# The expert gate's logits computed in four column groups of the array and summed by the product that turns them

## The chip, the core and the metric

One NeuronCore of a Trainium2 chip runs the whole program in one launch. The metric is the device time of one execution in microseconds (us), lower is better. The engines are TensorE (PE, with PEld for its weight loads), VectorE (DVE), ScalarE (ACT), GpSimd (POOL) and SyncE (SP), which here only issues DMAs. Each runs its own list of instructions in order, and semaphores tie them together.

## What is computed

Sixteen sequences of 512 tokens with 512 features pass a gated cross-attention (16 heads of 32) and then a mixture of 8 experts, of which each token takes 2:

```python
x = x + tanh(g_xattn) * xattn(layernorm(x), ctx, ctx, ...)
# the gate of the experts, on n = layernorm(x), [N, 512]; gate_w is [8, 512]
scores = softmax(n @ gate_w.T, axis=-1)
top_scores, sel = top_k(scores, 2)
# each token's two experts: silu(n @ w1[e]) * (n @ w3[e]) @ w2[e], weighed by top_scores
x = x + tanh(g_ffn) * sum_of_the_two
```

The change touches only `n @ gate_w.T`: per sequence a product of [512 tokens x 512 features] with [512 features x 8 experts].

## The kernel before

The program has three parts, one after the other. `project_qkv` makes Q, K and V. `attend_and_route` does the attention, the output projection, the second layernorm and the routing. `run_experts` gathers the tokens and runs the experts. The change is in the second part alone.

`attend_and_route` has no scheduler: every engine's function calls `slot(b, h)` for each sequence b and head h, and a slot has four steps kb = 0 to 3, one for each block of 128 keys or queries. A step is numbered 4h + kb, 0 to 63 in a sequence. In a step PE makes four products of 512 columns: the scores for the maxima (`smax_ps`, L928, head h), two for the weighted values (`pv_ps`, L941 and L942, head h-3), and the scores once more, transposed (`st_ps`, L950, head h-2). DVE reduces `smax_ps` to maxima (L760); PE may be two steps ahead of it, since `smax_ps` has two buffers. ACT makes the exponential of `st_ps` twice (L692, L693), POOL or DVE subtracts the two (`p_lo`, L499). In step 1 of each slot PE turns the maxima (L954) and DVE writes them into a row (L767). In heads with h % 4 of 0 or 1 DVE has reciprocals (L782) in steps 0 and 1.

The work of the sequence before, b-1, is strewn into these steps by tables of step numbers (L511 to L519): the output projection and residual from step 27 on, the layernorm at 44 to 46, four turns of the normalised tokens through `work_ps` at 48 to 51 (PE L994, ACT L721, which writes `x2t`), then the gate. `gate_logits` (L997) is called at steps 52, 54, 56 and 58: each call is one fp32 product of a [128 x 8] block of the gate's weights `gw` with a [128 x 512] block of `x2t`, and the four add up in partitions 0 to 7 of `work_ps`. At step 59 DVE copies these to `logits_t` (L797), at 60 PE turns them to [128 tokens x 8] four times (`turn_logits`, L1007), at 61 DVE has `route_scores`, at 62 ACT the exponential (L711), and at 63 DVE has `route_mask` (L866 to L888), 18 small instructions. The maxima of the next sequence's step 0 stand behind these on DVE. b = 0 and b = 1 are written out, b = 2 to 15 are a loop on each engine, and b = 16 is a tail that holds no attention of its own, only what is left of sequence 15. So 16 sequences pass the gate: 15 of them between steps of attention, the last in the tail.

At the start of this part SP issues six loads of constants (L538 to L541), which all count into `const_loaded`; ACT, DVE and PE wait for 96 (six times 16). The stacks of Q and K follow (L549), and then the first V block (L553).

Of the kernel before, what the change touches and what calls it, by code (L numbers as in the profile page):

```python
# [18 lines left out]
ALU = mybir.AluOpType  # L19
# [3 lines left out]
P = 128  # L23
# [304 lines left out]
def attend_and_route(nc, x, q_parts, k_parts, v_raw, wo_t, bv, bo, gates, gate_w_t, consts, x1_rows, rows, counts,  # L328
# [23 lines left out]
    with ExitStack() as ctx:  # L352
# [9 lines left out]
        gw = sb("gw", [P, KT, E])  # L362
# [39 lines left out]
        logits_t = sb("logits_t", [E, S])  # L402
# [16 lines left out]
        const_loaded = sem("const_loaded")  # L419
        const_ready = sem("const_ready")  # L420
# [95 lines left out]
        LOGITS_AT = [divmod(52 + 2 * k, KB) for k in range(KT)]  # L516
# [20 lines left out]
        def _(sp):  # L537
            for dst, src in ((wo_raw[:], wo_t.rearrange("(k p) n -> p k n", p=P)),  # L538
                             (gw[:], gate_w_t.rearrange("(k p) e -> p k e", p=P)),
                             (cst[:], consts), (gate_raw[:], gates), (bv_sb[:], bv), (bo_sb[:], bo)):  # L540
                sp.dma_start(dst, src).then_inc(const_loaded, 16)  # L541

# [81 lines left out]
        def _(pool):  # L624
            pool.memset(neg_half[:], -0.5).then_inc(const_ready, 1)
# [51 lines left out]
        def _(act):  # L677
            act.wait_ge(const_loaded, 96)
# [47 lines left out]
        def _(dve):  # L726
            dve.wait_ge(gate_ready, 2)
            dve.wait_ge(const_loaded, 96)
            dve.tensor_tensor(wo_lo[:], wo_raw[:], f32(wo_hi[:]), ALU.subtract).then_inc(bias_ps_ready, 1)
            dve.tensor_copy(tri[:], tri_f).then_inc(bias_ps_ready, 1)  # L730
            dve.memset(ones_bf[:], 1.0).then_inc(bias_ps_ready, 1)
            dve.memset(ones_f[:], 1.0).then_inc(bias_ps_ready, 1)
# [18 lines left out]
            def slot(b, h):  # L751
                first, tail = isinstance(b, int) and b == 0, isinstance(b, int) and b >= B
                u, c = H * b + h, b - 1
                for kb in range(KB):
# [31 lines left out]
                    if not first:  # L786
# [7 lines left out]
                        if (h, kb) == TAKE_LOGITS_AT:  # L794
                            dve.wait_ge(gated, b + 1)
                            at_least(dve, logits_turned, c)
                            dve.tensor_copy(logits_t[:], work_ps[0:E, :]).then_inc(logits_t_ready, 1)  # L797
# [112 lines left out]
        def _(pe):  # L910
            pe.wait_ge(const_loaded, 96)
# [6 lines left out]
            def slot(b, h):  # L918
                first, tail = isinstance(b, int) and b == 0, isinstance(b, int) and b >= B
                u, c = H * b + h, b - 1  # L920
                for kb in range(KB):
# [33 lines left out]
                    if not first:  # L955
# [5 lines left out]
                        if (h, kb) in LOGITS_AT:  # L961
                            gate_logits(b, LOGITS_AT.index((h, kb)))
# [34 lines left out]
            def gate_logits(b, k):  # L997
                if k == 0:
                    pe.wait_ge(x2t_ready, KT * b)
                last = pe.matmul(work_ps[0:E, :], gw[:, k, :], x2t[:, k, :], start=(k == 0), stop=(k == KT - 1))  # L1000
                if k == KT - 1:
                    last.then_inc(gated, 1)

            def turn_logits(b):
                pe.wait_ge(logits_t_ready, b)
                for t in range(TT):
                    last = pe.matmul(work_ps[:, t * E:t * E + E], logits_t[:, t * P:t * P + P], cst[0:E, 0:E], start=True, stop=True)  # L1007
# [415 lines left out]
```

## Time and profile before

| | us |
|---|---|
| median of 2 runs (lowest 5148.05, highest 5150.67) | 5149.36 |
| span of the profiled execution | 5148.3 |
| PE busy in it | 4579.8 (89%) |
| DVE busy | 2782.6 (54%) |
| ACT busy | 2098.6 (41%) |
| POOL busy | 1769.8 (34%) |

All times in the trace are us from the first instruction, from one execution. An instruction's own length comes behind its start; PE's matmuls are pipelined, so the pace of PE is read from the distance of starts, not from lengths. A wait is told in square brackets, with the instruction that ended it. `PEclk` is the share of full speed that TensorE's clock was granted: 1.0 is 2.4 GHz and 0.5 is 1.2 GHz. The profile has one fp32 product as two weight loads and two matmuls, so that a call of `gate_logits` stands as x2.

### The profile page before, as it was taken

What the parts mean: (1) busy time and instruction counts of PE and PEld (TensorE: products, weight loads), DVE (VectorE), ACT (ScalarE), POOL (GpSimd) and SP (SyncE); (2) the same over time, 40 slices, a digit from 0 to 9 for tenths busy, and PEclk for the clock granted to TensorE, in tenths of its full rate; (3) what the DMA queues carried; (4) which work ended last, traced back from release to release, by engine and by line L of the source; (5) the groups of instructions that cost most, each with busy time, mean ns of one, the idle gap of its engine ahead of it and who ended that gap; (6) DMA issues with size and microseconds to landing.
All of it is one profiled execution on the core that took longest, in us unless ns stands there. A gap on an engine that the chain in (4) does not pass through costs nothing. (4 is left out here: it accounts for less than half of the span.)

```text
span 5148.3 us, 78092 instructions
## 1 busy us (share of the span) xinstructions
PE 4579.8 (89%) x25610; PEld 3787.7 (74%) x25611; DVE 2782.6 (54%) x4666; ACT 2098.6 (41%) x4112; POOL 1769.8 (34%) x1342
## 2 busy tenths in 40 slices
PE   8999788777777777777767999999999999999999
PEld 7878555555555555555536999999999999999998
DVE  5455498888888888888853232232323223232322
ACT  2222186666666666666632232232323223232322
POOL 0000187666666666666642010020201001020100
PEclk9999898888888888888878999999999999999999
DMA  6666643333333333333314121121311212121111
GB/s 202 214 197 210 185 118 113 115 115 115 115 114 115 115 115 115 115 115 114 97 64 139 33 78 33 33 80 31 86 33 50 61 37 75 35 82 31 30 33 29
DMA packets 277419, 487.14 MB, mean 95 GB/s; under 512 B 52807, under 2 KB 69575, under 8 KB 277320
## 3 DMA queue, kind: packets, MB, share of 16 engines
q1 hardware_dynamic: 234280, 365.08, 24.4%
q0 software_dynamic: 43040, 121.13, 8.9%
q14 instruction: 85, 0.70, 0.1%
q8 instruction: 14, 0.23, 0.0%
HBM read 259.45 MB, written 176.29 MB: 85 GB/s over the span
## 5 line engine op out<-in xcount | busy, mean ns | idle before, releaser
L1339 PE MATMUL up_ps<-xt_hi,up_hi 128*128 128x256 f32 x4416 | 1237.6, 280 | 5.5 <-DVE up_lo L1281 5.5
L1341 PE MATMUL up_ps<-xt_lo,up_hi 128*128 128x256 f32 x4416 | 1233.5, 279 | 0.0
L1340 PE MATMUL up_ps<-xt_hi,up_lo 128*128 128x256 f32 x4416 | 1233.1, 279 | 0.0
L499 POOL TENSOR_TENSOR p_lo<-p_full,p_hi 128x512 fp32r<-128x512 f32 x768 | 997.9, 1312 | 574.6 <-ACT p_hi L693 572.2
L692 ACT ACTIVATE p_full<-st_ps 128x512 f32<-128x512 f32 x1024 | 620.1, 606 | 718.1 <-PE st_ps L950 714.4
L1179 POOL DMA_INDIRECT out_dram<-y,id_u x138 | 214.2, 1553 | 2029.4 <-DVE y L1290 1990.6
L928 PE MATMUL smax_ps<-kst,qst 96*128 96x512 f32 x1024 | 514.9, 504 | 367.8 <-DVE m_cols L760 364.3
L1300 DVE TENSOR_TENSOR h_raw<-gated_half,up_ps 128x256 f32<-128x256 f32 x552 | 232.4, 421 | 1122.6 <-ACT gated_half L1240 1122.4
L1339 PEld LDWEIGHTS up_ps<-xt_hi,up_hi 128*128 128x128 f32 x4416 | 829.9, 188 | 9.1 <-issue 5.9
L1341 PEld LDWEIGHTS up_ps<-xt_lo,up_hi 128*128 128x128 f32 x4416 | 831.2, 188 | 0.0
L1340 PEld LDWEIGHTS up_ps<-xt_hi,up_lo 128*128 128x128 f32 x4416 | 827.2, 187 | 3.2
L760 DVE TENSOR_REDUCE m_cols<-smax_ps 128x1 f32<-128x512 f32 x1024 | 684.1, 679 | 237.8 <-PE smax_ps L928 163.3
L928 PEld LDWEIGHTS smax_ps<-kst,qst 96*128 96x128 f32 x1024 | 220.9, 216 | 576.5 <-DVE m_cols L760 509.9
L693 ACT ACTIVATE p_hi<-st_ps 128x512 fp32r<-128x512 f32 x1024 | 619.2, 605 | 0.0
L1240 ACT ACTIVATE gated_half<-up_ps 128x256 f32<-128x256 f32 x552 | 211.5, 383 | 946.8 <-PE up_ps L1341 945.7
L941 PE MATMUL pv_ps<-p_hi,v 128*128 128x512 f32 x1024 | 460.9, 450 | 18.8 <-POOL p_lo L499 9.4
L950 PE MATMUL st_ps<-qst,kst 100*128 100x512 f32 x1024 | 453.0, 442 | 8.4 <-ACT p_hi L693 6.7
L942 PE MATMUL pv_ps<-p_lo,v 128*128 128x512 f32 x1024 | 448.5, 438 | 0.0
L1353 PE MATMUL down_ps<-down_hi,h_hi 128*128 128x512 f32 x1104 | 441.1, 400 | 0.0
L1355 PE MATMUL down_ps<-down_lo,h_hi 128*128 128x512 f32 x1104 | 435.2, 394 | 0.0
L1354 PE MATMUL down_ps<-down_hi,h_lo 128*128 128x512 f32 x1104 | 435.1, 394 | 0.0
L1240 ACT ACT_TABLE_LOAD x69 | 88.5, 1283 | 775.1 <-PE up_ps L1341 775.0
(179 smaller groups left out, 7105.8 us busy)
## 6 DMA issues: line engine op xcount, KB each, us to landing
xg<-rows SPq DMA_DIRECT2D x70, 512.0 KB, 4.0
qst<-q_parts SPq DMA_DIRECT2D x128, 256.0 KB, 3.6
kst<-k_parts SPq DMA_DIRECT2D x128, 256.0 KB, 3.4
up_raw<-in_w_dram POOLq DMA_DIRECT2D x32, 1024.0 KB, 8.9
ctx_raw<-in_ctx_t_dram SPq DMA_DIRECT2D x16, 1024.0 KB, 6.7
x_tok<-in_x_dram SPq DMA_DIRECT2D x16, 1024.0 KB, 9.4
k_parts<-kst_hi SPq DMA_DIRECT2D x64, 256.0 KB, 6.2
k_parts<-kst_lo SPq DMA_DIRECT2D x64, 256.0 KB, 5.6
```

The costliest lines, as they stand in the source:

```text
L499: eng.tensor_tensor(p_lo[:, kb, :], p_full[:, kb, :], f32(p_hi[:, kb, :]), ALU.subtract).then_inc(p_lo_dve if kb in DVE_LO else p_lo_pool, 1)
L692: act.activation(p_full[:, kb, :], st_ps[:, kb % 2, :], ACT.Exp, scale=SCALE)
L693: act.activation(p_hi[:, kb, :], st_ps[:, kb % 2, :], ACT.Exp, scale=SCALE).then_inc(exp_done, 1)
L760: dve.tensor_reduce(m_cols[:, h % 2, kb:kb + 1], smax_ps[:, kb % 2, :], AX_X, ALU.max).then_inc(max_done, 1)
L928: pe.matmul(smax_ps[:, kb % 2, :], qst[0:SK, h, blk], kst[0:SK, h, :], start=True, stop=True).then_inc(smax_done, 1)
L941: pe.matmul(pv_ps[:, hy % 2, :], v_head, p_hi[:, kb, :], start=(kb == 0), stop=False)
L942: last = pe.matmul(pv_ps[:, hy % 2, :], v_head, p_lo[:, kb, :], start=False, stop=(kb == KB - 1))
L950: pe.matmul(st_ps[:, kb % 2, :], kst[0:SK + KB, hw, blk], qst[0:SK + KB, hw, :], start=True, stop=True).then_inc(st_done, 1)
L1339: pe.matmul(out, up_hi[:, w, k, cols], xt_hi[:, k, :], start=(k == 0), stop=False)
L1340: pe.matmul(out, up_lo[:, w, k, cols], xt_hi[:, k, :], start=False, stop=False)
L1341: last = pe.matmul(out, up_hi[:, w, k, cols], xt_lo[:, k, :], start=False, stop=(k == KT - 1))
L1353: pe.matmul(down_ps[:, t, :], h_hi[:, m, tok], down_hi[:, m, :], start=(m == 0), stop=False)
```

## The change

The weights `gw` become 32 columns wide for each block of features, columns 8 to 31 filled with zeros by a memset on POOL. The four products no longer add up in PSUM. Each writes 32 partitions of its own: block k goes to partitions 32k to 32k+31 of `work_ps`, which is column group k of the array. All four stand together at step 58. DVE copies all 128 partitions to `logits_t`, and the product that turns the logits takes `fold` in place of an 8 x 8 identity: `fold` is [128 x 8] with ones at (32k + e, e), so it sums the four partial products. `fold` is made at the start by a copy and three adds on DVE. The load of `gw` moves behind the five other constants, waits for the memset, and has its own semaphore, so that `const_loaded` is awaited at 80. Copy, scores, exponential and mask keep their steps 59 to 63.

```diff
--- before.py
+++ after.py
@@ -359,7 +359,9 @@
         wo_raw = sb("wo_raw", [P, KT, D])
         wo_hi = sb("wo_hi", [P, KT, D], F32R)
         wo_lo = sb("wo_lo", [P, KT, D], F32R)
-        gw = sb("gw", [P, KT, E])
+        GW = 32
+        gw = sb("gw", [P, KT, GW])
+        fold = sb("fold", [P, E])
         cst = sb("cst", [P, consts.shape[1]])
         ident = cst[:, 0:P]
         tri_f = cst[:, P:2 * P]
@@ -399,7 +401,7 @@
         neg_half = sb("neg_half2", [P, TT])
         xr = sb("xr", [P, TT, RW])
         x2t = wo_raw
-        logits_t = sb("logits_t", [E, S])
+        logits_t = sb("logits_t", [P, S])
         rt = sb("rt", [P, 12, TT, E])
         r4 = sb("r4", [P, 10, TT])
         mask = sb("mask", [P, TT, E], BF16)
@@ -417,6 +419,9 @@
         turn_ps = ps("turn_ps", [P, S])

         const_loaded = sem("const_loaded")
+        gw_zeroed = sem("gw_zeroed")
+        gw_loaded = sem("gw_loaded")
+        fold_steps = sem("fold_steps")
         const_ready = sem("const_ready")
         bias_ps_ready = sem("bias_ps_ready")
         smax_done = sem("smax_done")
@@ -513,7 +518,7 @@
         MOMENTS_AT, *NORM_AT = [divmod(44 + n, KB) for n in range(3)]
         TURN_AT = [divmod(48 + k, KB) for k in range(KT)]
         X2T_AT = [divmod(48 + k, KB) for k in range(KT)]
-        LOGITS_AT = [divmod(52 + 2 * k, KB) for k in range(KT)]
+        LOGITS_AT = divmod(58, KB)
         TAKE_LOGITS_AT, TURN_LOGITS_AT, SCORES_AT, EXP_AT, MASK_AT = [divmod(59 + n, KB) for n in range(5)]

         RANK_AT, SLOTS_AT = (0, 3), (1, 1)
@@ -536,9 +541,11 @@
         @block.sync
         def _(sp):
             for dst, src in ((wo_raw[:], wo_t.rearrange("(k p) n -> p k n", p=P)),
-                             (gw[:], gate_w_t.rearrange("(k p) e -> p k e", p=P)),
+
                              (cst[:], consts), (gate_raw[:], gates), (bv_sb[:], bv), (bo_sb[:], bo)):
                 sp.dma_start(dst, src).then_inc(const_loaded, 16)
+            sp.wait_ge(gw_zeroed, 1)
+            sp.dma_start(gw[:, :, 0:E], gate_w_t.rearrange("(k p) e -> p k e", p=P)).then_inc(gw_loaded, 16)

             def load_stacks(b, h):

@@ -622,6 +629,7 @@

         @block.gpsimd
         def _(pool):
+            pool.memset(gw[:], 0.0).then_inc(gw_zeroed, 1)
             pool.memset(neg_half[:], -0.5).then_inc(const_ready, 1)
             pool.memset(zero_rows, 0.0).then_inc(const_set, 1)

@@ -675,7 +683,7 @@

         @block.scalar
         def _(act):
-            act.wait_ge(const_loaded, 96)
+            act.wait_ge(const_loaded, 80)
             act.activation(wo_hi[:], wo_raw[:], ACT.Copy).then_inc(gate_ready, 1)
             act.activation(gate[:], gate_raw[:], ACT.Tanh).then_inc(gate_ready, 1)

@@ -725,10 +733,14 @@
         @block.vector
         def _(dve):
             dve.wait_ge(gate_ready, 2)
-            dve.wait_ge(const_loaded, 96)
+            dve.wait_ge(const_loaded, 80)
             dve.tensor_tensor(wo_lo[:], wo_raw[:], f32(wo_hi[:]), ALU.subtract).then_inc(bias_ps_ready, 1)
             dve.tensor_copy(tri[:], tri_f).then_inc(bias_ps_ready, 1)
             dve.memset(ones_bf[:], 1.0).then_inc(bias_ps_ready, 1)
+            dve.tensor_copy(fold[:], ident[:, 0:E]).then_inc(fold_steps, 1)
+            for k in range(1, KT):
+                dve.wait_ge(fold_steps, k)
+                dve.tensor_tensor(fold[:], fold[:], ident[:, k * GW:k * GW + E], ALU.add).then_inc(fold_steps, 1)
             dve.memset(ones_f[:], 1.0).then_inc(bias_ps_ready, 1)
             dve.tensor_copy(tok_id[:], cst[:, 2 * P + TT * E:2 * P + TT * E + TT]).then_inc(bias_ps_ready, 1)
             dve.tensor_copy(carry[:], cst[:, 2 * P + TT * E + TT:2 * P + TT * E + TT + E]).then_inc(bias_ps_ready, 1)
@@ -794,7 +806,7 @@
                         if (h, kb) == TAKE_LOGITS_AT:
                             dve.wait_ge(gated, b + 1)
                             at_least(dve, logits_turned, c)
-                            dve.tensor_copy(logits_t[:], work_ps[0:E, :]).then_inc(logits_t_ready, 1)
+                            dve.tensor_copy(logits_t[:], work_ps[:]).then_inc(logits_t_ready, 1)
                         if (h, kb) == SCORES_AT:
                             route_scores(b)
                         if (h, kb) == MASK_AT:
@@ -908,7 +920,7 @@

         @block.tensor
         def _(pe):
-            pe.wait_ge(const_loaded, 96)
+            pe.wait_ge(const_loaded, 80)
             pe.wait_ge(bias_ps_ready, 10 + KT)
             for k in range(KT):
                 pe.matmul(work_ps[:], bv_wide[:, k, :], wo_raw[:, k, :], start=(k == 0), stop=False)
@@ -958,8 +970,8 @@
                             out_projection(b, n // NG, n % NG)
                         if (h, kb) in TURN_AT:
                             turn_x2(b, TURN_AT.index((h, kb)))
-                        if (h, kb) in LOGITS_AT:
-                            gate_logits(b, LOGITS_AT.index((h, kb)))
+                        if (h, kb) == LOGITS_AT:
+                            gate_logits(b)
                         if (h, kb) == TURN_LOGITS_AT:
                             turn_logits(b)
                     if (h, kb) == RANK_AT and past_first(b):
@@ -994,17 +1006,19 @@
                     last = pe.transpose(work_ps[:, t * P:t * P + P], xr[:, t, k * P:k * P + P], ident)
                 last.then_inc(xn2_turned, 1)

-            def gate_logits(b, k):
-                if k == 0:
-                    pe.wait_ge(x2t_ready, KT * b)
-                last = pe.matmul(work_ps[0:E, :], gw[:, k, :], x2t[:, k, :], start=(k == 0), stop=(k == KT - 1))
-                if k == KT - 1:
-                    last.then_inc(gated, 1)
+            def gate_logits(b):
+                if isinstance(b, int) and b == 1:
+                    pe.wait_ge(gw_loaded, 16)
+                    pe.wait_ge(fold_steps, KT)
+                pe.wait_ge(x2t_ready, KT * b)
+                for k in range(KT):
+                    last = pe.matmul(work_ps[k * GW:k * GW + GW, :], gw[:, k, :], x2t[:, k, :], start=True, stop=True)
+                last.then_inc(gated, 1)

             def turn_logits(b):
                 pe.wait_ge(logits_t_ready, b)
                 for t in range(TT):
-                    last = pe.matmul(work_ps[:, t * E:t * E + E], logits_t[:, t * P:t * P + P], cst[0:E, 0:E], start=True, stop=True)
+                    last = pe.matmul(work_ps[:, t * E:t * E + E], logits_t[:, t * P:t * P + P], fold[:], start=True, stop=True)
                 last.then_inc(logits_turned, 1)

             def rank(b):
```

Three pieces show what moves. First PE at step 52 in the loop over b, before:

```order
1258 L928 MATMUL smax_ps<-kst,qst 128x512
1259 L495 ISA
1260 L941 MATMUL pv_ps<-p_hi,v_1 128x512
1261 L942 MATMUL pv_ps<-p_lo,v_1 128x512
1262 L950 MATMUL st_ps<-qst,kst 128x512
1263 L1000 MATMUL work_ps<-wo_raw,gw 8x512
1264 L928 MATMUL smax_ps<-kst,qst 128x512
```

And the same place after the change, where the products have the line numbers of the changed file (L940 is L928 of before, L962 is L950); `wo_raw` is the tile that holds `x2t`:

```order
1254 L479 ISA
1255 L940 MATMUL smax_ps<-kst,qst 128x512
1256 L500 ISA
1257 L953 MATMUL pv_ps<-p_hi,v_1 128x512
1258 L954 MATMUL pv_ps<-p_lo,v_1 128x512
1259 L962 MATMUL st_ps<-qst,kst 128x512
1260 L940 MATMUL smax_ps<-kst,qst 128x512
```

No product of the gate stands between `st_ps` of step 52 and `smax_ps` of step 53 any more; the same holds at steps 54 and 56. Then PE at steps 58 to 60, before:

```order
1300 L950 MATMUL st_ps<-qst,kst 128x512
1301 L1000 MATMUL work_ps<-wo_raw,gw 8x512
1302 L474 REGISTER_ALU
1303 L928 MATMUL smax_ps<-kst,qst 128x512
1304 L941 MATMUL pv_ps<-p_hi,v_1 128x512
1305 L942 MATMUL pv_ps<-p_lo,v_1 128x512
1306 L950 MATMUL st_ps<-qst,kst 128x512
```

After the change:

```order
1294 L962 MATMUL st_ps<-qst,kst 128x512
1295 L1015 MATMUL work_ps<-wo_raw,gw 32x512 x4
1296 L479 REGISTER_ALU
1297 L940 MATMUL smax_ps<-kst,qst 128x512
1298 L953 MATMUL pv_ps<-p_hi,v_1 128x512
1299 L954 MATMUL pv_ps<-p_lo,v_1 128x512
1300 L962 MATMUL st_ps<-qst,kst 128x512
```

One product of 8 columns has become four of 32 columns in a row; `smax_ps` of step 59 stands behind all four.

## Rows read from the trace of the kernel before

**Rows 1.** The page: the span in 40 slices, tenths busy, and granted clock.

```profile
PE   8999788777777777777767999999999999999999
DVE  5455498888888888888853232232323223232322
ACT  2222186666666666666632232232323223232322
PEclk9999898888888888888878999999999999999999
```

**Rows 2.** Windows of the three parts: us, busy by engine, clock, DMA share, GB/s.

```profile
601.00:2700.00 2099.00, 1608.01 (x5930) 1082.48 (x5930) 1736.15 (x2624) 1291.68 (x2482) 1418.15 (x1103) 0.85 0.38 113
```

**Rows 3.** Gate products and turns: ns min/median/max, first and last start.

```profile
L1000 PE MATMUL work_ps<-wo_raw,gw x128: 592/596/1061, 802.9 to 2688.9; 128*8 128x512 f32 x128
...
L1007 PE MATMUL work_ps<-cst,logits_t x112: 251/251/272, 940.1 to 2617.6; 8*128 8x8 f32 x112
```

**Rows 4.** Timeline of PE, one sequence in the loop, steps 52 to 60.

```profile
1961.46 0.40 PE L942 MATMUL pv_ps<-p_lo,v 128*128 128x512 f32 x1
1961.70 0.40 PE L950 MATMUL st_ps<-qst,kst 100*128 100x512 f32 x1
1962.03 1.02 PE L1000 MATMUL work_ps<-wo_raw,gw 128*8 128x512 f32 x2
1962.98 0.50 PE L928 MATMUL smax_ps<-kst,qst 96*128 96x512 f32 x1
...
1971.32 1.03 PE L1000 MATMUL work_ps<-wo_raw,gw 128*8 128x512 f32 x2
1972.27 0.50 PE L928 MATMUL smax_ps<-kst,qst 96*128 96x512 f32 x1
...
1974.34 1.05 PE L1007 MATMUL work_ps<-cst,logits_t 8*128 8x8 f32 x8
1975.32 0.50 PE L928 MATMUL smax_ps<-kst,qst 96*128 96x512 f32 x1
```

**Rows 5.** Timeline of DVE, the same steps.

```profile
1961.43 0.69 DVE L760 TENSOR_REDUCE m_cols<-smax_ps 128x1 f32<-128x512 f32 x1 [1.20 <-PE smax_ps L928]
1962.04 0.94 DVE L782 RECIPROCAL recip<-sums 128x128 f32<-128x128 f32 x1
1962.90 0.63 DVE L499 TENSOR_TENSOR p_lo<-p_full,p_hi 128x512 fp32r<-128x512 f32 x1
1963.52 0.69 DVE L760 TENSOR_REDUCE m_cols<-smax_ps 128x1 f32<-128x512 f32 x1
1964.34 0.68 DVE L767 SCALAR_TENSOR_TENSOR qst<-turn_ps,cst 4x512 fp32r<-4x512 f32 x1
1965.05 0.95 DVE L782 RECIPROCAL recip<-sums 128x128 f32<-128x128 f32 x1
1965.92 1.43 DVE L760 TENSOR_REDUCE m_cols<-smax_ps 128x1 f32<-128x512 f32 x2
...
1972.81 0.69 DVE L760 TENSOR_REDUCE m_cols<-smax_ps 128x1 f32<-128x512 f32 x1 [0.91 <-PE smax_ps L928]
```

**Rows 6.** Timeline of DVE and of PE around the mask, the same sequence.

```profile
1991.61 0.69 DVE L760 TENSOR_REDUCE m_cols<-smax_ps 128x1 f32<-128x512 f32 x1 [5.24 <-issue]
...
1992.36 0.80 PE L928 MATMUL smax_ps<-kst,qst 96*128 96x512 f32 x1 [11.65 <-DVE m_cols L760]
```

**Rows 7.** Timeline of ACT, steps 55 and 56.

```profile
1967.36 0.60 ACT L692 ACTIVATE p_full<-st_ps 128x512 f32<-128x512 f32 x1 [1.00 <-PE st_ps L950]
```

**Rows 8.** Timeline of the tail, all engines.

```profile
2684.38 0.14 PEld L1000 LDWEIGHTS work_ps<-wo_raw,gw 128*8 128x8 f32 x1 [0.72 <-issue]
2685.23 0.14 PEld L1000 LDWEIGHTS work_ps<-wo_raw,gw 128*8 128x8 f32 x1 [0.72 <-issue]
...
2689.53 0.68 DVE L797 COPY logits_t<-work_ps 8x512 f32<-8x512 f32 x1 [13.23 <-PE work_ps L1000]
```

**Rows 9.** Waits in the first 40 us of this part: us, times, longest.

```profile
ACT v L700 <- DMA v_in<-v_raw: 26.5, 1, 26.5
```

**Rows 10.** Windows of one sequence, columns as in rows 2.

```profile
1925.00:1945.00 20.00, 18.42 (x78) 13.57 (x76) 16.41 (x24) 13.32 (x27) 13.91 (x12) 1.00 0.40 118
1962.00:1972.30 10.30, 10.30 (x36) 4.74 (x35) 9.05 (x13) 7.95 (x16) 7.08 (x6) 1.00 0.16 41
1992.30:1998.00 5.70, 5.64 (x25) 3.90 (x26) 5.29 (x8) 2.62 (x5) 1.27 (x1) 0.50 0.00 0
```

## The prediction

> **What bounds the kernel now.** I read the page's 40 slices first: the second part of the program is the stretch where DVE shows 8 and PE 7, and in the third part PE shows 9 [rows 1]. The change touches only the second, 2099 us long, in which PE is busy 1608, DVE 1736, ACT 1292 and POOL 1418 us [rows 2]. No engine fills it, so who waits for whom has to be read step by step. The line's own rows come next. The gate's products are 128 matmul records: 16 sequences, four calls, two records a call [rows 3]. The turns of 14 sequences in a row start between 940.1 and about 2616.8 (the last record starts 0.8 us behind its group's first), so a sequence takes 1676.7 / 13 = 129.0 us [rows 3].
>
> The timeline then shows who sets the pace at the gate. From 1962 to 1972.3 PE is busy all 10.30 us at full clock [rows 10], and the others wait for it: DVE 0.91 us before the maximum of step 59 [rows 5], ACT 1.00 us at step 55 [rows 7]. Behind step 63 it turns round: DVE does its mask, idles 5.24 us, and PE has stood 11.65 us when the maxima come again [rows 6]. DVE's list is in order and its mask stands at step 63, so the mask, the stall and the next sequence all begin earlier by what PE gains up to step 59. The reader is to see that this is the only stretch that matters: a us gained here is a us of the sequence's 129, if no other engine holds DVE back.
>
> **What is taken out at steps 52, 54 and 56.** A product of the gate costs PE more than its own stream. The step's last product starts at 1961.70, the gate's at 1962.03, the next `smax_ps` at 1962.98 [rows 4]: 1.28 us, where 0.24 would lie between two starts (1961.46 to 1961.70, rows 4). One call is 1.04 us, three are 3.1 us per sequence.
>
> Not all of it arrives, since DVE is close behind. Its row of work from the maximum of step 52 to that of step 55, by the distances of starts [rows 5], is 0.61 maximum, 0.86 reciprocal, 0.62 `p_lo`, 0.61 maximum, 0.71 row of maxima, 0.87 reciprocal and 1.22 for two maxima: 5.50 us from 1961.43, so 1966.93. PE may start `smax_ps` of step 56 when the maximum of 54 is done, 1966.32, and of step 58 when that of 56 is done, 1967.54, or when its own steps 56 and 57 are over: 1966.35 + 2 x 0.94 + 0.10 for the turned maxima, 1968.3. Step 58's `st_ps` starts three products of 0.24 later, near 1969.1, and the gate's group 0.33 after that, near 1969.45. Before, it started at 1971.32 [rows 4]. So **1.85 us** of the 3.1 arrive at step 58, and DVE takes the rest. ACT has its exponentials in time: at step 55 it waits 1.00 us for PE [rows 7].
>
> **What is put in at step 58.** This is the unknown, and the trace of before has no two products that run beside each other. One call takes 0.95 us to the next `smax_ps` [rows 4]. In the tail, at half clock, the records of successive passes start 0.85 us apart [rows 8], so a pass is 0.43 us at full clock, two are 0.85, and 0.10 is left for leaving the narrow shape. Four calls have eight passes. Three outcomes bound the group:
>
> - All four side by side: 0.95 us.
> - Nothing side by side: 8 x 0.43 + 0.10 = 3.5 us.
> - Side by side, but started in the order of the program: each product is a pair of passes on one column group, and the second must wait for the first. The next group's first pass stands behind that second one and runs beside it. The eight passes then take five stages: 5 x 0.43 + 0.10 = **2.25 us**.
>
> I take the third. The records of a call stand in the trace as load, pass, load, pass, with the second pass 0.43 behind the first, and I see nothing that lets a later product overtake a waiting one.
>
> The Trainium skill says of this in "TensorE: Matmul & The Clock Gate", section "Part 3: Packing small matmuls", that matmuls in different column groups run at once (three of them 2.38 times as fast as one after the other) with a few ns between starts, and also that matmuls keep the program's order in start and end. By its span formula alone the group would be 0.97 us, an estimate from that page; by its rule of order it is the stagger above. No row here shows either yet.
>
> **Per sequence.** Gain 1.85 at the group's start, plus the old product's 0.95, less the group's 2.25: 0.55 us. The turn of the logits changes only in its number of rows. It stands 0.98 us before the next `smax_ps` [rows 4]; eight loads of 128 columns stay eight. It loses its change of shape, since its products now have the shape of their neighbours: at most the 0.10 us on either side. I take 0.1 and keep 0 and 0.2 for the range. The copy to `logits_t` reads 512 elements a partition as before, on more partitions; I take nothing, as the maximum, also 512 elements but on 128 partitions, takes the same (0.69 against 0.68 us, rows 5 and 8). Sum 0.65 us, 15 times: 9.8 us.
>
> **The tail.** There nothing stands between the calls and the clock is half: eight passes of 0.85 become five, 2.6 us less, all of it on the path, since DVE waits for it [rows 8].
>
> **The start.** POOL has a memset more, DVE four small instructions, near 1 us together by the length of the small ones there. I cost them at nothing: the first V block holds ACT, and through it the exponentials, until it has landed, 26.5 us of waiting [rows 9]. Without that cover it is 1 us, once. SP issues the same DMAs; the wait for the memset stands before the stacks' loads, but the memset is POOL's first instruction and SP has five others to issue first.
>
> **Sum.** 5148.3 - 9.8 - 2.6 = 5135.9 for the profiled execution, which lies 1.1 us under the median of the two runs: **5137 us**.
>
> **The rivals.**
>
> *All four at once.* Each sequence gains 1.85 + 0.1 us, the tail six passes, 5.1 us: 15 x 1.95 + 5.1 = 34 us, 5115 us. For it: the shapes are made for this. Against it: the pair of passes on one group, in order. Chance 0.22.
>
> *Nothing at once.* The group is 3.5 us, and the step loses 1.85 + 0.95 - 3.5 = -0.7 us, less 0.1 for the turn: 15 x 0.6 = 9 us more, 5158 us, slower than before though within 2%. It decides from a group longer than 2.8 us. What speaks for it is that everything is now in one place while DVE takes back 1.25 of the 3.1 us ahead of it; against it, that column groups have their own cells and PSUM partitions. Chance 0.20.
>
> *The gain is given back behind the mask.* PE comes back from its stall at half clock, 0.50 in the 5.7 us behind it [rows 10]. If it starts 0.65 us earlier and the clock does not come back earlier too, the half-clock stretch is longer, and part of the gain is lost: 5137 becomes up to 5149. I cannot exclude it. Chance 0.12.
>
> *The clock falls at the gate.* If PE, now waiting for DVE there, were granted half clock from step 52 to 62, each of the 10 steps would take 0.9 us more, 9 us per sequence and 135 us in all, 5284 us. Against it: from 1925 to 1945 PE is busy 18.42 of 20 us with gaps and keeps 1.00 [rows 10], and the new gaps at steps 53 to 57 are 1.25 us together. Chance 0.02.
>
> **How the numbers follow.** The stagger has 0.44, all at once 0.22, nothing at once 0.20, given back 0.12, the clock 0.02. The range runs from the first rival to the second, 5113 to 5160. The likeliest one's own range is 5130 to 5143. A measurement of this kernel can tell about 2% from no change, 103 us; only the last case is beyond it. Faster 0.01, within 2% 0.97, slower 0.02.
>
> **What would show it.** In the trace after: the group of eight records at step 58 and its distance to the next `smax_ps` (2.25, 0.95 or 3.5 us); within it, second passes beside the next first passes. The group's start, about 8.0 us behind the start of step 52's maximum, where the product of step 58 stood 9.9 us behind it (1971.32 less 1961.43). The distance of the turns from one sequence to the next, 128.3 in place of 129.0. The tail's group at 4.3 us. I am wrong if ACT or POOL turns out to hold steps 53 to 58, or if the group has starts in another order.

## The result, and the profile after

| | before | after |
|---|---|---|
| median of 2 runs, us | 5149.36 | 5104.98 |
| span of the profiled execution, us | 5148.3 | 5102.0 |

The ratio is 0.9913 (interval 0.9885 to 0.9942): 44 us faster, 0.9%. It lies below the range of 5113 to 5160 and beyond the rival "all four at once", which gave 5115. The direction and "within 2%" were right; the size was not.

The page of the changed kernel, slices and clock as in [rows 1], with DVE between them:

```profile
PE   8999787777777777777748999999999999999999
DVE  5454498888888888888843232232323223232322
PEclk9999898888888888888869999999999999999999
```

The picture is the one of before; only the second part ends earlier. The lines of the gate, and of the turn in the same 14 sequences as in [rows 3]:

```profile
L1015 PE MATMUL work_ps<-wo_raw,gw x128: 592/616/1062, 806.8 to 2641.1; 128*32 128x512 f32 x128
...
L1021 PE MATMUL work_ps<-fold,logits_t x112: 184/256/257, 932.1 to 2574.6; 128*128 128x8 f32 x112
```

A sequence takes (2574.6 - 0.7 - 932.1) / 13 = 126.3 us, where it took 129.0. PE at steps 58 to 60 of the same sequence as in [rows 4], start and length in us:

```profile
1939.20 0.39 PE L962 MATMUL st_ps<-qst,kst 100*128 100x512 f32 x1
1939.52 1.07 PE L1015 MATMUL work_ps<-wo_raw,gw 128*32 128x512 f32 x8
1940.52 0.50 PE L940 MATMUL smax_ps<-kst,qst 96*128 96x512 f32 x1
...
1942.49 0.97 PE L1021 MATMUL work_ps<-fold,logits_t 128*128 128x8 f32 x8
1943.32 0.47 PE L940 MATMUL smax_ps<-kst,qst 96*128 96x512 f32 x1
```

Eight records of the gate span 1.07 us, and 1.00 us from their first start the next `smax_ps` starts. One call of before, two records, took 0.95 [rows 4]. In the trace the first four of the eight start within 20 ns of one another, from 1939.521 to 1939.541, 6 to 7 ns apart, and the other four 0.45 us later, from 1939.975 to 1939.995. So all four products run at once, each of their two passes beside its like. Nothing is staggered. The turn took 0.98 us to the next product and now takes 0.83, both at full clock.

DVE from step 52 to 55, as in [rows 5]:

```profile
1931.43 0.69 DVE L772 TENSOR_REDUCE m_cols<-smax_ps 128x1 f32<-128x512 f32 x1 [1.19 <-PE smax_ps L940]
1932.04 0.94 DVE L794 RECIPROCAL recip<-sums 128x128 f32<-128x128 f32 x1
1932.89 0.63 DVE L504 TENSOR_TENSOR p_lo<-p_full,p_hi 128x512 fp32r<-128x512 f32 x1
1933.44 0.68 DVE L772 TENSOR_REDUCE m_cols<-smax_ps 128x1 f32<-128x512 f32 x1
1934.15 0.68 DVE L779 SCALAR_TENSOR_TENSOR qst<-turn_ps,cst 4x512 fp32r<-4x512 f32 x1
1934.86 0.95 DVE L794 RECIPROCAL recip<-sums 128x128 f32<-128x128 f32 x1
1935.73 1.92 DVE L772 TENSOR_REDUCE m_cols<-smax_ps 128x1 f32<-128x512 f32 x3
```

It runs without a gap, as the prediction's walk had it (and goes on so until 1943.83, where it waits 0.26 us for PE: in these steps DVE has taken over from PE as what sets the pace), and the group starts at 1939.52, 8.09 us behind the start of step 52's maximum; 8.0 was forecast and 9.9 was before.

For the comparisons below a sequence of the loop is cut into five stretches, each the mean over b = 2 to 14 of the profiled execution, between starts of named instructions: from the first maximum to `smax_ps` of step 52, from there to `smax_ps` of 59, to the first instruction of the mask, to its last, and to the next sequence's first maximum, which I call the return since the loop's branch lies in it.

| kernel | 1st to 52 | 52 to 59 | 59 to mask | mask | return | mean sequence |
|---|---|---|---|---|---|---|
| before | 98.53 | 11.38 | 6.64 | 7.29 | 5.34 | 128.81 |
| after | 98.27 | 9.60 | 6.37 | 7.39 | 4.72 | 125.99 |

(The stretches are measured over shifted ends, so their sum is 0.3 to 0.5 us above the mean sequence, which goes from one first `smax_ps` to the next.)

Of 46.3 us in the two spans, 13 sequences of the loop hold 13 x 2.82 = 36.7, the sequences 0, 1 and 15 hold 5.1, the tail 2.7, and 1.8 lie outside: 1.3 in the first part and 0.4 in the third, which the change does not touch, and 0.1 at the start of the second. The 2.82 us of a sequence are, by the table, 1.78 from step 52 to 59, 0.62 in the return, 0.27 from 59 to the mask and 0.26 in the first stretch, less 0.10 in the mask.

### The profile page after: what moved, and what is told of

The parts are those of the page before. It is cut to its first block and busy times, and to the rows that moved or that the text cites. A ratio compares the mean times of both kernels' runs of the same rounds, so it can differ in the third digit from the quotient of the medians.

```text
span 5102.0 us, 78098 instructions
## 1 busy us (share of the span) xinstructions
PE 4512.9 (88%) x25610; PEld 3777.1 (74%) x25611; DVE 2766.9 (54%) x4670; ACT 2092.2 (41%) x4112; POOL 1760.8 (35%) x1343
## 5 line engine op out<-in xcount | busy, mean ns | idle before, releaser
L940 PE MATMUL smax_ps<-kst,qst 96*128 96x512 f32 x1024 | 512.4, 501 | 398.6 <-DVE m_cols L772 394.7
L940 PEld LDWEIGHTS smax_ps<-kst,qst 96*128 96x128 f32 x1024 | 220.6, 215 | 576.9 <-DVE m_cols L772 514.5
L962 PE MATMUL st_ps<-qst,kst 100*128 100x512 f32 x1024 | 448.7, 438 | 8.4 <-ACT p_hi L701 6.7
```

The source lines that it names most:

```text
L940: pe.matmul(smax_ps[:, kb % 2, :], qst[0:SK, h, blk], kst[0:SK, h, :], start=True, stop=True).then_inc(smax_done, 1)
```

## The experiments

All times are medians, and ratios are to the kernel before on the same chip, in the same job. The kernel before gave medians of 5150.4 to 5153.8 there, and the changed kernel, run again, 5102.68.

**The column groups without running at once.** The changed kernel, its calls spread as before:

```diff
-        LOGITS_AT = divmod(58, KB)
+        LOGITS_AT = [divmod(52 + 2 * k, KB) for k in range(KT)]
...
-                for k in range(KT):
-                    last = pe.matmul(work_ps[k * GW:k * GW + GW, :], gw[:, k, :], x2t[:, k, :], start=True, stop=True)
+                last = pe.matmul(work_ps[k * GW:k * GW + GW, :], gw[:, k, :], x2t[:, k, :], start=True, stop=True)
```

> The changed kernel with its four products back at steps 52, 54, 56 and 58, each still in its own column group with the fold. Theory A (the gain is that the four products run at once and that PE leaves and enters the narrow shape once): each call costs 1.0 us to the next smax_ps as before, PE gains only the turn's 0.25 us, so step 52 to 59 takes 11.4 us as before and a sequence about 0.3 us less, 5 us in all. Theory B (part of the gain is the DVE's return at the end of the loop, which became 0.62 us shorter with the instructions added on DVE): that part stays here too, 13 times 0.6 is 8 us more; the kernel then stands near 5135. Without B near 5143.

Measured 5127.39, ratio 0.9953 (0.9937 to 0.997). Steps 52 to 59 took 11.48 us, as expected, yet the kernel was 25 us faster than before, more than either theory gave. The return was 4.71 us as in the changed kernel, and the stretch up to step 52 was 97.91.

A mean sequence was 127.49 us, 1.32 below the kernel before: 0.63 in the return, 0.62 in the stretch up to step 52 and 0.27 from 59 to the mask, less 0.10 each from 52 to 59 and in the mask. So about 24 us (ratio 0.9953) come without the products running at once in the loop; 3 of them lie in the tail, where the spread calls follow one another directly and do run at once. And what comes with it is the rest to 0.9913 (0.9907 when run again), 21 to 24 us. From step 52 to 59 alone the difference is 1.88 us a sequence; the changed kernel loses 0.36 of it in the first stretch, 98.27 us against 97.91.

**Together, but in one column group.** The kernel before, with its four calls at step 58:

```diff
-        LOGITS_AT = [divmod(52 + 2 * k, KB) for k in range(KT)]
+        LOGITS_AT = divmod(58, KB)
...
-                            gate_logits(b, LOGITS_AT.index((h, kb)))
+                            for k in range(KT):
+                                gate_logits(b, k)
```

> The kernel before with its four products all at step 58, still in one column group and adding up in PSUM. Expected from the passes of 0.43 us: the group takes 8 x 0.43 + 0.10 = 3.5 us to the next smax_ps, starts 1.8 us earlier than the product of step 58 did, so step 52 to 59 takes 11.4 - 1.8 - 0.95 + 3.5 = 12.1 us; 5148 + 15 x 0.7 = 5159. If instead the placing alone brought the gain, it would be near 5105.

Measured 5156.86, ratio 1.001 (1.0001 to 1.002). PE's timeline at step 58:

```profile
1968.44 3.60 PE L1001 MATMUL work_ps<-wo_raw,gw 128*8 128x512 f32 x8
1971.97 0.50 PE L928 MATMUL smax_ps<-kst,qst 96*128 96x512 f32 x1
```

The group takes 3.53 us to the next product (forecast 3.5) and steps 52 to 59 12.13 (forecast 12.1). The price of a pass, 0.43 us, and the walk through DVE's row both hold. The placing alone gains nothing.

**Two column groups, two orders.** The changed kernel, with products 0 to 3 in the groups of a list (GROUP_OF = [0, 0, 1, 1] or [0, 1, 0, 1]), the second product in a group adding to the first, and the fold over two groups:

```diff
-                for k in range(KT):
-                    last = pe.matmul(work_ps[k * GW:k * GW + GW, :], gw[:, k, :], x2t[:, k, :], start=True, stop=True)
+                for n, g in enumerate(GROUP_OF):
+                    k = n
+                    last = pe.matmul(work_ps[g * GW:g * GW + GW, :], gw[:, k, :], x2t[:, k, :], start=(n == FIRST[g]), stop=(n == LAST[g]))
```

> The changed kernel with its four products in two column groups in place of four, in the order group 0, 0, 1, 1, the second of each adding to the first. Passes in the strict order of the program: group 0's four passes, then group 1's beside them only from the second group's first pass on: 7 stages, 3.1 us to the next smax_ps. If the passes are issued as the trace after shows them (all first passes of a row of products, then all second ones), the order of groups matters little: 1.9 to 2.3 us. Nothing else changes.

> The same in the order group 0, 1, 0, 1. Strict order: stages 0a, 0b with 1a, 1b with nothing before it, again: 5 to 6 stages, 2.2 to 2.7 us. As the trace after shows them, first and second passes of a pair of neighbours go out together: 4 stages, 4 x 0.43 + 0.14 = 1.85 us.

PE's timeline of the first:

```profile
1944.17 1.92 PE L1020 MATMUL work_ps<-wo_raw,gw 128*32 128x512 f32 x8
1946.02 0.50 PE L940 MATMUL smax_ps<-kst,qst 96*128 96x512 f32 x1
```

And of the second:

```profile
1942.53 1.91 PE L1020 MATMUL work_ps<-wo_raw,gw 128*32 128x512 f32 x8
1944.37 0.50 PE L940 MATMUL smax_ps<-kst,qst 96*128 96x512 f32 x1
```

Both take 1.85 us, four stages of 0.43 and 0.13; the kernels took 5113.96 and 5109.83 in a single run of each. In the order 0, 0, 1, 1 the order of the source, product by product with both passes in a row, would have taken seven stages. The eight records start in four pairs instead, 0.43 to 0.45 us apart, and within a pair 13 ns apart (7 ns in the order 0, 1, 0, 1). So the passes of the second group don't wait for those of the first that stand ahead of them in the source.

The Trainium skill ("TensorE: Matmul & The Clock Gate", section "Part 3: Packing small matmuls") says that column groups run at once; this the runs confirm. It also says that matmuls keep the program's order in start and end. If the two passes of each product followed one another in the program that the chip ran, these runs contradict it; if the compiled program has them in another order, they don't. Which of the two holds is not shown: the records name a line, not which half of which product.

**The group where PE waits anyway.** The changed kernel, with `LOGITS_AT = divmod(55, KB)` in place of 58.

> The changed kernel with the group at step 55 in place of 58. In the trace after, PE stands 1.03 us before smax_ps of step 56, waiting for DVE, and none at 58. Theory (the group is paid only where PE has no wait): the 1.28 us that the group takes from step 58 fall into that wait, the sequence gets up to 1.0 us shorter, 15 us in all, near 5090. If DVE or ACT has taken over as the bound from 52 to 59, nothing changes, 5105.

Measured 5102.44, ratio 0.9907 (0.989 to 0.9923), the same as the changed kernel. Steps 52 to 59 fell to 8.76 us, but 59 to the mask rose from 6.37 to 7.64 and the mask fell to 6.67: 23.07 in place of 23.36. DVE's timeline shows why:

```profile
1803.64 1.92 DVE L772 TENSOR_REDUCE m_cols<-smax_ps 128x1 f32<-128x512 f32 x3
1805.47 1.44 DVE L504 TENSOR_TENSOR p_lo<-p_full,p_hi 128x512 fp32r<-128x512 f32 x1
1806.83 0.68 DVE L772 TENSOR_REDUCE m_cols<-smax_ps 128x1 f32<-128x512 f32 x1
1807.54 0.68 DVE L779 SCALAR_TENSOR_TENSOR qst<-turn_ps,cst 4x512 fp32r<-4x512 f32 x1
1808.26 1.29 DVE L772 TENSOR_REDUCE m_cols<-smax_ps 128x1 f32<-128x512 f32 x2
1809.46 0.68 DVE L809 COPY logits_t<-work_ps 128x512 f32<-128x512 f32 x1
1810.06 0.68 DVE L772 TENSOR_REDUCE m_cols<-smax_ps 128x1 f32<-128x512 f32 x1
1810.66 1.67 DVE L504 TENSOR_TENSOR p_lo<-p_full,p_hi 128x512 fp32r<-128x512 f32 x1
```

No row has a wait any more. The `p_lo` of step 56 takes 1.44 us, as in the changed kernel (1.43 at 1937.57), but the one of step 60 takes 1.67 in place of 0.69 (1942.87 in the trace after). DVE is the bound from step 53 on, and PE has no more to give at this place. The forecast of 5090 supposed that it had; its own second case, 5105, came.

**The mask three steps earlier.** The same, and copy, turn, scores, exponential and mask at 56 to 60.

> The changed kernel with the group at step 55 and what follows three steps earlier: copy 56, turn 57, scores 58, exponential 59, mask 60. PE is at most two steps (2 us) ahead of DVE when DVE stops. Now DVE stops once, mask 7.4 us and return of the loop 4.7 us together; with three steps between them PE's lead covers a part of each of the two stops: up to 2 us less per sequence, 15 x 2 = 30 us, 5075. If DVE's own list is the bound (its work is the same), nothing is gained, 5102.

Measured 5099.62, ratio 0.9902 (0.9885 to 0.9918), 3 us below the changed kernel beside it and not told apart from it. PE's two stops are there, 7.19 and 1.55 us, less together than the one of 11.07 in the changed kernel, but a sequence is only 125.28 us against 125.99. The 2 us a sequence did not come; the expectation's last case, DVE's own list as the bound, fits, and was not tried apart.

**The fold alone.** The kernel before, with the fold made at the start and never used:

```diff
             dve.memset(ones_bf[:], 1.0).then_inc(bias_ps_ready, 1)
+            dve.tensor_copy(fold[:], ident[:, 0:E]).then_inc(fold_steps, 1)
+            for k in range(1, KT):
+                dve.wait_ge(fold_steps, k)
+                dve.tensor_tensor(fold[:], fold[:], ident[:, k * 32:k * 32 + E], ALU.add).then_inc(fold_steps, 1)
```

> The kernel before with the fold made by its four instructions on DVE at the start, and not used. If DVE's 5.3 us between the mask and the next maximum depend on where its instructions lie in memory, this gap moves by some tenths of a us and the kernel by up to 13 x 0.6 = 8 us (5140); if they don't, it stays at 5.3 us and the kernel at 5149.

Measured 5137.71, ratio 0.9969 (0.9957 to 0.9982): 15 us faster for four instructions more, which run once. In its trace the return is 0.20 us shorter than before and the stretch up to step 52 0.82 us. And with eleven adds in place of three:

> The kernel before with the unused fold made with eleven adds in place of three. If the place of DVE's instructions decides how long the return of the loop takes, it changes again against the 5.34 us of before and the 5.14 us of the fold made once; if the fold's 15 us were the clock's doing alone, the return stays near one of these and the time between 5135 and 5152.

Measured 5134.09, ratio 0.9963 (0.9948 to 0.9977). The waits of DVE before a sequence's first maximum that end with nothing the profile shows (total us, times, longest), kernel before:

```profile
DVE m_cols L760 <- issue: 67.2, 13, 5.4
```

With the fold made once:

```profile
DVE m_cols L766 <- issue: 64.6, 13, 5.2
```

With eleven adds:

```profile
DVE m_cols L766 <- issue: 57.3, 13, 4.9
```

And the changed kernel:

```profile
DVE m_cols L772 <- issue: 54.8, 12, 5.0
```

That is 5.17, 4.97, 4.41 and 4.57 us a return. (The returns of the tables are 0.17 us longer, since they are counted from the start of the mask's last instruction.) Nothing in the loop differs between the first three kernels; only what stands ahead of it does, and with it the return changes by up to 0.76 us.

The profile does show what this wait is for, in the view of the DMA queues. In the kernel before, from 1987 to 1991.6, between the mask and the next maximum (1991.61, [rows 6]), two packets of 8 KB come in on a queue that carries instructions (packets, MB, share):

```profile
q14 instruction: 2, 0.02, 1.9%
```

The second lands at 1989.74, 1.87 us before the maximum starts. It is so in every return of every trace but that of the kernel with the mask at step 60, whose returns have one packet: two packets, and the maximum 1.80 to 1.86 us on the mean behind the landing of the second (1.65 to 1.89 over all 208 returns), while the returns themselves, from the end of the mask, spread from 3.6 to 5.6 us. I read this so: DVE waits for its own instructions when the loop turns round. (The records of the packets do not name the engine that they are for.) What was added ahead of the loop on DVE moves the first packet: on the mean it starts 1.98 us behind the mask in the kernel before, 0.97 with the fold and 0.27 with eleven adds. In the kernel before the two follow each other at once and the second takes 0.96 us; with the fold they stand apart and it takes 0.34.

The place of the instructions is not all of it. The changed kernel has the same list of instructions on DVE as the kernel before with the fold, and its return is 4.72 us where that one's is 5.14; with the four calls together in one group, where nothing is changed on DVE, it was 5.54 against 5.34. Single returns within one kernel differ by 0.4 to 1.5 us, so 0.2 is little, but 0.4 is not. What sets the start of the second packet stays open.

**A delay ahead of the mask.** The changed kernel with `dve.memset(idle_t[:], 0.0)` at the head of `route_mask`, where DVE sets the pace, over 512 and then over 1536 elements; then three reciprocals of 128:

```diff
                 n[0] = 1
+                dve.memset(idle_t[:], 0.0)
                 dve.wait_ge(exp_gate_ready, b)
```

> The changed kernel with one memset of 512 elements on DVE ahead of the mask, where nothing hides it: 0.44 us on the path of each of 14 sequences in the loop. Theory P (proportional): 5103 + 6 = 5109, sequences of 126.4 + 0.4 us. Theory L (a sequence's time settles at 126.3 or 129.7 us because steps 0 to 52 run partly at half clock and take up what is added elsewhere): mean sequence still 126.0, 5103 to 5105, and the stretch from the first maximum to step 52 shorter by 0.4 us.

> The same with a memset of 1536 elements, 1.34 us, which the run with it behind the mask showed. Theory P: 5103 + 20 = 5123, each sequence 127.7 us. Theory L: the settled value 126.3 is left, sequences of unlike length between 126.3 and 129.7 us, or all 129.7; between 5115 and 5150, not in proportion to the first delay.

> The changed kernel with three reciprocals of 128 elements on DVE ahead of the mask, 0.86 us each by the distance of their starts in the trace before: 2.6 us on the path, 1.5 to 2.2 of them left once POOL's overlap with the mask is gone. The delays of 0.44 and 1.34 us left the mean sequence at 126.0 to 126.1 us. Theory L (steps 0 to 52 take it up, by about 0.7 us at most, and not more): now it shows, mean sequence 127.0 to 127.8 us, 5120 to 5130. Theory H (something else bounds the sequence at 126.3 us and hides any delay ahead of the mask): still 126.0 and 5105.

The kernel before with the 512 elements:

> The kernel before with one memset of 512 elements on DVE ahead of its mask, 0.44 us. Its 13 sequences in the loop lie at 129.2 us, most at 129.7. Theory P: +6 us, 5157. Theory L: the stretch up to step 52, 98.5 us in the trace before and 97.6 to 98.0 in most other runs, is already stretched; the delay is taken up there and the kernel stays within 3 us of 5150.

The last reads odd, and it is the plainest of them: with work added, the kernel before became faster, which neither theory had (5157, or within 3 us of 5150). On the changed kernel theory P fails at the second delay, 5104.94 against 5123, and theory L at the third, 5110.26 against 5120 to 5130. The four times of the changed kernel are not told apart by their intervals.

| kernel | us | ratio (interval) | 1st to 52 | 59 to mask + mask | return | mean sequence |
|---|---|---|---|---|---|---|
| changed, run again | 5102.68 | 0.9907 (0.989 to 0.9924) | 98.36 | 13.76 | 4.64 | 125.98 |
| + 0.44 us | 5106.47 | 0.991 (0.9893 to 0.9927) | 97.86 | 14.17 | 4.78 | 126.08 |
| + 1.34 us | 5104.94 | 0.9909 (0.9892 to 0.9925) | 97.79 | 14.61 | 4.33 | 125.99 |
| + 2.6 us | 5110.26 | 0.9918 (0.9902 to 0.9935) | 97.68 | 14.76 | 4.31 | 126.04 |
| before | 5152 | | 98.53 | 13.93 | 5.34 | 128.81 |
| before + 0.44 us | 5144.70 | 0.9977 (0.9967 to 0.9986) | 97.90 | 13.93 | 5.18 | 128.05 |

Two things take the delays up. The first is in the mask. Of DVE's small operations on two tensors, most take 0.95 to 1.2 us while POOL has one of its own running, and all take 0.19 alone. (In the masks of the kernel before all 60 that stand beside POOL took 0.96 to 1.19; in the changed kernel the mask's first one, L880, took 0.19 beside POOL in all 14 cases. So it isn't POOL's running alone.) With the delay of 2.6 us, DVE:

```profile
1944.85 2.56 DVE L879 RECIPROCAL idle_t<-ones_f 128x128 f32<-128x128 f32 x3
...
1947.70 1.21 DVE L883 TENSOR_TENSOR rt<-rt,r 128x32 f32<-128x32 f32 x1
...
1949.17 0.96 DVE L886 TENSOR_TENSOR rt<-rt,r 128x32 f32<-128x32 f32 x1
1950.16 0.19 DVE L887 TENSOR_TENSOR rt<-rt,cst 128x32 f32<-128x32 f32 x1
```

POOL has work in that stretch until 1950.07 and then none for 11.88 us:

```profile
1947.60 2.47 POOL L505 TENSOR_TENSOR p_lo<-p_full,p_hi 128x512 fp32r<-128x512 f32 x2
1961.95 1.27 POOL L505 TENSOR_TENSOR p_lo<-p_full,p_hi 128x512 fp32r<-128x512 f32 x1 [11.88 <-ACT p_hi L702]
```

A mask that starts later meets less of POOL's work: it shrank from 7.39 to 5.79 us, and 2.6 us of delay became 1.0 in the two stretches together. The first two expectations left this out; the third allowed for it, with 1.5 to 2.2 us left. In the kernel before the 0.44 us do not show there at all, 13.93 us in both.

The second is the stretch up to step 52, in which the delays don't stand: 98.36 us without a delay, 97.68 to 97.86 with one, and 98.53 against 97.90 for the kernel before. Its work is the same in all. Windows over two sequences of before, b = 8 and b = 10, from one first `smax_ps` to the next (us; busy and count of PE, PEld, DVE, ACT, POOL; granted clock; DMA; GB/s):

```profile
1592.70:1719.80 127.10, 97.01 (x372) 65.54 (x371) 107.70 (x164) 80.61 (x156) 88.21 (x70) 0.88 0.39 116
1848.50:1978.50 130.00, 101.78 (x372) 69.17 (x371) 110.03 (x164) 80.86 (x156) 88.62 (x70) 0.84 0.39 114
```

The same instructions, 2.9 us apart, and the longer one has the lower clock. Eight of the 13 loop sequences of before are of 129.3 to 130.0 us, and only two of 127.0 to 127.3. With 0.44 us added, sequences of 127.0 to 127.7 stand between those of 128.4 to 129.9, and the time at half clock (1.2 GHz), added up from the granted clock in the trace, falls from 38.1 to 35.7 us a sequence. In the kernel before the sequences of 127.0 and 127.3 us have 30.7 us at half clock and those of 129.7 to 130.0 have 41.0. In the changed kernel twelve of 13 are of 126.1 to 126.5, with 37.8 us at half clock on the mean. I read this so: sequences repeat one another in length because the clock falls and rises at the same places in them, and a small shift can break a poor pattern or keep a good one.

This is argued, and not all of it fits. For it: over the traces of all kernels but one, the mean first stretch goes roughly with its own time at half clock, from 98.53 us with 31.9 in the kernel before to 97.61 with 28.8 in the order 0, 1, 0, 1. Against it: in the kernel with the mask at step 60 the stretch has only 23.4 us at half clock and takes 97.95, and in the changed kernel the two sequences with 41.0 us at half clock take 126.4 and 126.5, hardly more than the 126.1 to 126.4 of those with 37.5. That the clock is the cause was not tried apart.

**A delay behind the mask.** The same memsets at the end of `route_mask`:

> The changed kernel with one memset of 512 elements on DVE behind each mask, about 0.46 us (its like took 0.48 us at the start of this part). Theory P (time passes on in proportion): 15 x 0.46 is 7 us more than the changed kernel, 5112. Theory L (a sequence's time settles on values at which it meets the clock's rises and falls at the same places each time, 126.3 and 129.7 us in the traces so far): either nothing is seen, 5105, with sequences of 126.3 us and less time elsewhere, or more than 7 us.

> The same with a memset of 1536 elements, about 1.4 us. Theory P: 15 x 1.4 = 21 us more, 5126, every sequence 127.7 us. Theory L: sequences jump to a mean that is not 1.4 us above: mixed ones of 126 to 130 us, or all of 129.7 (50 us more, 5155), and the granted clock over a sequence differs with its length.

Measured 5107.42, ratio 0.9916 (0.99 to 0.9933), and 5105.48, ratio 0.9912 (0.9896 to 0.9929). These don't tell the theories apart, for the place was badly chosen: the memset runs while DVE waits out the loop's return.

```profile
1953.66 1.34 DVE L903 MEMSET idle_t<- 128x1536 f32 x1 [0.26 <-issue]
1958.48 0.69 DVE L773 TENSOR_REDUCE m_cols<-smax_ps 128x1 f32<-128x512 f32 x1 [3.48 <-issue]
```

From the memset's start to the maximum it is 4.82 us. They are why the delays were put ahead of the mask.

## Why the prediction missed

**What bounds the stretch, and the walk to step 58: right.** The group starts 8.09 us behind step 52's maximum (8.0 forecast). With all four in one group the walk gave steps 52 to 59 to 0.03 us. The start of this part costs nothing, as taken: from POOL's first memset to the first `smax_ps` it is 23.5 us before and 23.4 after.

**The step that failed first: "What is put in at step 58".** I took five stages, 2.25 us, by supposing that a later product can't start ahead of a waiting pass. The group takes 1.00 us, and the order 0, 0, 1, 1 shows that it can. That is 1.25 us a sequence, 19 us in 15. The right outcome stood beside it as a rival at 0.22. "I see nothing that lets a later product overtake" was no evidence, since the trace of before has no two products in different column groups. (The estimate of 0.97 us that stands beside it comes out as 0.96 by its own terms, 0.95 and three small gaps. The trace has 6 to 7 ns between those starts, and 1.00 us.)

With this outcome the sum's other terms hold: 52 to 59 less 1.78 and 59 to mask less 0.27 are 2.05 a sequence, where the rival had 1.95. The turn, at 0.83 us and 0.24 behind the last product, gave 0.24 of it; 0.1 was taken and 0.2 the bound.

**The tail: mis-sized, through the clock.** The rival had 5.1 us from six passes at half clock. The tail, from the last `smax_ps` to the first product of the third part, fell by 2.7. The gate's product to DVE's copy fell from 5.97 us (2683.56 to 2689.53, rows 8) to 2.00, 3.97 less. The forecast of eight half-clock passes before, 6.8 us, was too long because the clock did not stay at half: from 2688.3 on it was granted full. And the turn of the logits behind it, 1.05 us before, takes 1.87 after. Windows over the turn, before and after, columns as in [rows 2]:

```profile
2690.27:2691.32 1.05, 1.05 (x8) 0.96 (x8) 0.00 (x0) 0.00 (x0) 0.00 (x0) 1.00 0.00 0
2642.94:2644.80 1.86, 1.86 (x8) 1.78 (x8) 0.00 (x0) 0.00 (x0) 0.00 (x0) 0.50 0.00 0
```

Before, PE had been busy with the gate's products for 4.74 of the 4.80 us to 2688.3, and the turn ran at full clock; after, with a gate of 2 us, it ran at half. So 0.8 us went back there. With the same 128 rows the turn's eight records span 0.97 us at full clock in the loop (1942.49) and 1.87 at half in the tail, so the clock is enough to explain it, without the rows.

**Not in the forecast at all: the return.** I read 5.24 us of DVE's idle as fixed [rows 6]. It fell by 0.62, 8 us in 13 sequences. It ends with the landing of instructions, and the fold, costed "at nothing", moves it; but the fold alone took only 0.20 off it, and what took the other 0.42 is open.

**The clock: right that it answers, wrong in which way.** The rival "given back behind the mask" supposed that a shift costs time. The fold alone and the delay on the kernel before show that it can as well give time: the stretch up to step 52, whose work nobody changed, took 98.53 us in the kernel before and 97.57 to 97.98 in its four variants. In the changed kernel it gave 0.26 us a sequence, 3 us in all.

Put together, 21 to 24 us come from the four products at once (against the kernel with the calls spread), and about 24 come without it: in that kernel's trace the return and the first stretch hold some 8 us each in 13 sequences, the turn 4 and the tail 3. How these parts share the changed kernel's gain is not settled beyond its one trace: each changes when the other does. The range missed by 8 us, since it was built from the three outcomes of one unknown and held no width for what moves with every edit here: kernels with the same work in the loop differed by 15 to 20 us. The rival's 5115 was too long too, though it had the products right: its tail was 2.4 us too large, and the return and the first stretch, 11 us, were in no case.

## What to carry to other kernels

Here four fp32 products of 32 columns in four column groups cost what one costs, 1.00 us against 0.95, both passes of each included, and with two groups the order of the groups made no difference; count such a set as one. Look whether another engine then sets the pace: here DVE had no gap left, and moving the set to where PE waits gained nothing more. Where a loop is paced by one engine's stop and a clock that falls in it, an edit of some tenths of a us has to be measured beside one that only shifts things (an unused instruction, a short delay), or a gain of half a per cent can't be put down to the idea. Ask of an engine's idle at the loop's end whether it waits for data or for its own instructions, and look at the queue that carries them: 1.34 us of work put behind the last instruction did not show there, and the wait changed by up to 0.76 us with instructions that stand ahead of the loop.

## What was not expected of the hardware

- A group of four fp32 products in four column groups took 1.00 us to the next product where one took 0.95; two and two took 1.85 us, whether in the order 0, 0, 1, 1 or 0, 1, 0, 1 (one run of each).
- The turn with 128 rows takes 0.83 us to the next product at full clock, and its eight records span 1.87 us at half; with 8 rows it was 0.98 to the next product, at full clock. A change of the products' shape added 0.09 us ahead of it (0.33 us from the last start in place of 0.24).
- DVE's return at the end of its loop, 4.41 to 5.17 us on the mean by what stood ahead of the loop, ended 1.80 to 1.86 us behind the landing of the second of two packets of instructions.
- An operation of DVE on two tensors of 32 elements took 0.19 us alone and mostly 0.95 to 1.2 us while POOL ran one of 512.
- 0.44 us of work added to each sequence made the kernel before faster, ratio 0.9977 (0.9967 to 0.9986).
